# A two-layer attention and mixture-of-experts kernel: the second half moved into the first half's block, on its semaphores, with a shorter second routing

### What is the reference?

```python
xn = layernorm(x)
s = L0_attn(xn)                  # 16 heads of 8, relative bias, projection, layer norm
g = silu(L0_ffn(xn))             # top-1 of 8 experts, 512 hidden, gelu
x = x + s * g
xn = layernorm(x)
s = L1_attn(xn)                  # one head of 128, rotated q and k, softmax * 0.9**|n-m|
# L1_ffn: top-2 of 8 experts and one shared expert, each (x W1) * silu(x W3) @ W2, 256 hidden
logits = (xn @ Wr) / sqrt(128)
idx = top_k(logits + rb, 2);  w = softmax(logits[idx])
g = silu(sum_k w_k * expert[idx_k](xn) + shared(xn))
x = x + s * g
```

### Which lines change?

1. **One block.** The second half's engine functions are no longer a block of their own: `second(...)` returns them, and each is called behind the middle's (`tensor_m(pe)`, then `tensor_2(pe)`, and so on). The meeting of all engines between the halves is gone. In its place stand single waits: `sh_up` on the middle's reads of its bank, `sh_down` on its last results, `weights` on the logits, the scatters on `placed` (1 and 2, one count for each choice's positions), SyncE on `owned` (the experts of the tiles).
2. **Reused semaphores.** Most of the second half's semaphores are the first half's own, taken in order (`again`). So they have to be cleared first: SyncE clears the set in the middle as before, a drain behind it increments `cleared`, and TensorE waits for it before `up(0)`. The middle's semaphores are not cleared any more.
3. **Reused memory.** Its buffers lie over the first half's (head stacks, parts, expert weights, fill buffers); its banks are the first half's 8.
4. **Second routing.** The router's result is scaled and biased in one step, and ScalarE keeps the logits (`keep_logits`); the mask is one add; counts are copied behind a zero, so that their running sum excludes the own tile; totals are one reduce; starts one fused step; the last minimum writes integers. 13 operations to the mask in place of 15 and 18 behind it in place of 23, and two memsets ahead of the wait for the router.
5. **Ranks** go to a bank of their own (`p_r`) and stand before `down(2)`, not `down(3)`.
6. **Scatter pace**: four for each scored batch in place of three.
7. **Row order.** An id is now p * 32 + t, so a partition's tokens are neighbours in `tok0` and `tok1`, and slots are loaded two neighbours to a partition. Loads of y and of the mix read pieces of 2 KB in place of 512 B, those of slots (in both expert stages) 1152 B in place of 576 B.

```diff
@@ class Sems
+    def clear(self, sp, cleared):
         for one in self.all:
             sp.sem_clear(one)
+        sp.drain().then_inc(cleared, 1)
+
+    def again(self):
+        left = iter(self.all)
+        return lambda: next(left)
@@ middle, sync
-            sp.dma_start(y[r][:], D["tok0"][GT * P * g:GT * P * (g + 1), :].rearrange("(t p) d -> p t d", p=P)
+            sp.dma_start(y[r][:], D["tok0"][0:B * S, :].rearrange("(p t) d -> p t d", p=P)[:, GT * g:GT * (g + 1), :]
                          ).then_inc(y_in[r], 16)
         for name in ("x_ok", "xn_ok", "prod_ok", "turned"):
             sp.wait_ge(s[name], 1)
-        before_it.clear(sp)
         sp.wait_ge(s["tables_in"], 48)
+        before_it.clear(sp, s["cleared"])
@@ middle, up
         if i == 0:
             pe.wait_ge(s["tables_in"], 48)
+            pe.wait_ge(s["cleared"], 1)
@@ middle, tensor
-            if i == 3:
+            if i == 2:
                 rank(pe)
@@ middle, scalar
+    def keep_logits(act):
+        act.wait_ge(s["sel_ok"], 1)
+        act.activation(R.logits[:].rearrange("p t e -> p (t e)"), p_g[:, 0:E * NT], ACT.Copy, scale=SCALE1
+                       ).then_inc(s["logits_ok"], 1)
         read_up(act, 0)
+        keep_logits(act)
@@ middle, vector
-        step(dve.tensor_scalar(R.logits[:], p_g[:, 0:E * NT].rearrange("p (t e) -> p t e", e=E), SCALE1, None,
-                               ALU.mult))
-        step(dve.tensor_tensor(sel[:], R.logits[:], R.rb[:].unsqueeze(1).to_broadcast(per_tile), ALU.add))
+        dve.scalar_tensor_tensor(out=sel[:], in0=p_g[:, 0:E * NT].rearrange("p (t e) -> p t e", e=E), scalar=SCALE1,
+                                 in1=R.rb[:].unsqueeze(1).to_broadcast(per_tile), op0=ALU.mult, op1=ALU.add
+                                 ).then_inc(s["sel_ok"], 1)
...
-        step(dve.tensor_tensor(chosen[:], R.pick[0][:], R.pick[1][:], ALU.add))
-        dve.tensor_copy(mask_bf[:].rearrange("p e t -> p t e"), chosen[:]).then_inc(s["mask_ok"], 1)
+        dve.tensor_tensor(mask_bf[:].rearrange("p e t -> p t e"), R.pick[0][:], R.pick[1][:], ALU.add
+                          ).then_inc(s["mask_ok"], 1)
...
-        step(dve.tensor_copy(total[:, 0:1], upto[:, 0, NT - 1:NT]))
-        step(dve.tensor_tensor(total[:, 1:E], upto[:, 1:E, NT - 1], upto[:, 0:E - 1, NT - 1], ALU.subtract))
+        step(dve.tensor_reduce(total[:], counts, X, ALU.add))
...
-        step(dve.tensor_tensor(start[:], ends[:], tiles[:], ALU.subtract))
-        step(dve.tensor_scalar(start[:], start[:], float(SLOTS), None, ALU.mult))
-        step(dve.tensor_tensor(start[:, 1:E], start[:, 1:E], upto[:, 0:E - 1, NT - 1], ALU.subtract))
+        step(dve.scalar_tensor_tensor(out=start[:], in0=ends9[:, 0:E], scalar=float(SLOTS), in1=upto[:, :, 0],
+                                      op0=ALU.mult, op1=ALU.subtract))
-        step(dve.tensor_tensor(slot[:], slot[:], count[:], ALU.subtract))
@@ first_half, each engine
             tensor_m(pe)
+            tensor_2(pe)
@@ first_half, gpsimd
-            pool.iota(ids_of(R, range(NT)), [[P, NT], [0, 1]], base=0, channel_multiplier=1)
+            pool.iota(ids_of(R, range(NT)), [[1, NT], [0, 1]], base=0, channel_multiplier=NT)
@@ second_half -> second, sync
+        sp.wait_ge(ms["owned"], 1)
         for i in range(ahead):
             load_w(sp, i)
-            sem.clear_old(sp)
@@ gpsimd
-                if n >= 2 * n_own and (n - 2 * n_own) % 3 == 0:
-                    pool.wait_ge(s["scored"], min((n - 2 * n_own) // 3 + 1, FIRST))
+            if n >= 2 * n_own and (n - 2 * n_own) % 4 == 0:
+                pool.wait_ge(s["scored"], (n - 2 * n_own) // 4 + 1)
+        pool.wait_ge(ms["xn_ok"], NT)
+        pool.wait_ge(ms["placed"], 1)
...
+        pool.wait_ge(ms["placed"], 2)
@@ tensor
     def sh_up(pe, i):
         n, u = i - own[0], i % 2
+        if n < 2:
+            pe.wait_ge(ms["read_ok"], 2 * (SHARED0 - 1 + n))
     def sh_down(pe, i):
+        if n < 2:
+            pe.wait_ge(ms["y_ok"], SHARED0 - 1 + n)
@@ vector, weights
+        dve.wait_ge(ms["logits_ok"], 1)
```

More of the change, by code:

```diff
@@ L310, in vector @@
[L310 to L313 removed]
+        step(dve.tensor_copy(count1[:, 1:E * NT + 1], p_r[:, E * NT:2 * E * NT]))
+        step(dve.tensor_tensor_scan(flat(upto[:]), count1[:, 0:E * NT], R.zeros[:], 0.0, ALU.add, ALU.add))
@@ new lines, in second, with load_w @@
+    first_sent, second_sent = sem.pair("h1_first_sent"), sem.pair("h1_second_sent")
+    w_in = [again() for r in range(ahead)]
+    x_ready = [again() for r in range(ahead)]
+    sent = [sem(f"h1_sent{r}") for r in range(ahead)]
+    top_in = [again() for r in range(TOPS)]
+    own = range(SHARED0, SHARED)
+    n_own = len(own)
+    first, rest = range(0, FIRST), range(FIRST, B)
+    def load_w(sp, i):
+        r = i % ahead
+        e = sp.value_load(R.tile_expert[0:1, i:i + 1], min_val=0, max_val=E - 1)
+        wait_if(sp, s["down_ok"], i - ahead + 1)
+        sp.dma_start(w[r], D["W"][1][e, :, :]).then_inc(w_in[r], 16)
@@ new lines, in store, with sync @@
+    def store(sp, b):
+        sp.dma_start(D["out"][S * b:S * (b + 1), :].rearrange("(t p) d -> p t d", p=P),
+                     R.x[:, 2 * b:2 * b + 2, :]).then_inc(s["out_done"], 16)
+    def sync(sp):
+        sp.wait_ge(ms["owned"], 1)
+        for i in range(ahead):
+            load_w(sp, i)
+        for half in range(2):
+            sp.wait_ge(second_sent[half], 16 * (NT // 2))
+        for i in range(ahead - 2):
+            load_x(sp, i)
+        for i in range(tiles):
+            if i + ahead < tiles:
+                load_w(sp, i + ahead)
+            if ahead - 2 <= i + ahead - 2 < tiles:
+                load_x(sp, i + ahead - 2)
+        for r in range(ahead):
+            sp.wait_ge(sent[r], 32 * len(range(r, tiles, ahead)))
+        for g in range(NG):
+            load_top(sp, g)
+        for b in range(B):
+            if b in OF_DVE1:
+                sp.wait_ge(s["dve_x"], 1 + OF_DVE1.index(b))
+            else:
+                sp.wait_ge(s["pool_x"], b + 1)
+            store(sp, b)
+        sp.wait_ge(s["out_done"], 16 * B)
@@ new lines, in tensor, with sh_gate @@
+    def tensor(pe):
+        sh_up(pe, own[0])
+        for i in own:
+            if i + 1 in own:
+                sh_up(pe, i + 1)
+            sh_down(pe, i)
+        attend(pe, first)
+        turn(pe, 0)
+        turn(pe, 1)
+        up(pe, 0)
+        for i in range(tiles):
+            if i + 2 < tiles:
+                turn(pe, i + 2)
+            if i + 1 < tiles:
+                up(pe, i + 1)
+            down(pe, i)
+        attend(pe, rest)
+    def sh_gate(act, i):
+        n, u = i - own[0], i % 2
+        act.wait_ge(s["sh_up"], n + 1)
+        wait_if(act, s["sh_hid"], n - 1)
+        act.activation(pre[u].rearrange("p c s -> p (c s)"), ph[u][1][:], ACT.Silu).then_inc(s["sh_pre"], 1)
@@ new lines, in read_scores, with scalar @@
+    def read_scores(act, batches):
+        lo, hi = batches[0], batches[-1]
+        read_v(act, lo)
+        for b in batches:
+            exponent(act, b)
+            if b > lo:
+                read_turned(act, b - 1)
+            if b < hi:
+                read_v(act, b + 1)
+            if b > lo:
+                out(act, b - 1)
+        read_turned(act, hi)
+        out(act, hi)
+    def scalar(act):
+        for i in own:
+            sh_gate(act, i)
+        for n in range(2):
+            act.wait_ge(s["diff_ok"], n + 1)
+            act.activation(R.weight[n][:], top_logit[n], ACT.Exp).then_inc(s["exps"], 1)
+        read_scores(act, first)
+        x_copy(act, 0)
+        x_copy(act, 1)
+        gate_it(act, 0)
+        for i in range(tiles):
+            if i + 2 < tiles:
+                x_copy(act, i + 2)
+            if i + 1 < tiles:
+                gate_it(act, i + 1)
+        read_scores(act, rest)
+        gate_all(act)
@@ new lines, in weights, with step @@
+    def weights(dve):
+        done = [0]
+        def step(ins):
+            done[0] += 1
+            ins.then_inc(s["steps"], 1)
+            dve.wait_ge(s["steps"], done[0])
+        dve.wait_ge(ms["logits_ok"], 1)
+        for n in range(2):
+            step(dve.tensor_tensor(hit[:], R.logits[:], R.pick[n][:], ALU.mult))
+            step(dve.tensor_reduce(top_logit[n], hit[:], X, ALU.add))
+        step(dve.tensor_tensor(best[:], top_logit[0], top_logit[1], ALU.max))
+        for n in range(2):
+            dve.tensor_tensor(top_logit[n], top_logit[n], best[:], ALU.subtract).then_inc(s["diff_ok"], 1)
@@ L1862 @@
+    return sync, tensor, scalar, gpsimd, vector
 class Second:
```

911 lines of the change are left out of this document (404 added, 507 removed).

### What does the profiler show before the change?

One profiled execution on the slowest core, in us unless ns is written; L12 is line 12 of the kernel. 1 busy time (PEld: TensorE's weight loads), 2 busy tenths in 40 slices (PEclk: granted clock), 3 DMA queues, 4 the chain that ended last, 5 costly groups with the idle time before them and its releaser, 6 DMA issues. The chain is left out here.

```text
span 726.7 us, 15498 instructions
## 1 busy us (share of the span) xinstructions
PE 624.5 (86%) x4794; PEld 518.4 (71%) x4794; DVE 448.8 (62%) x1825; ACT 373.2 (51%) x904; POOL 468.9 (65%) x591
## 2 busy tenths in 40 slices
PE   5797899999999999999995399699994999999820
PEld 3595677777777776689994287587993999999620
DVE  6537988888888788554442746446771333333696
ACT  6634677777777777634442554123553433333331
POOL 7534578988989889455554744275775466666444
PEclk9668999999999999999998559799997999999965
DMA  8552535454444445157774300421112578773534
GB/s 256 165 163 102 181 132 156 152 179 133 139 150 155 154 162 189 58 181 234 234 236 140 86 1 1 154 94 41 55 50 85 154 236 246 230 244 100 142 115 116
DMA packets 85888, 105.42 MB, mean 145 GB/s; under 512 B 9584, under 2 KB 66160, under 8 KB 85808
## 3 DMA queue, kind: packets, MB, share of 16 engines
q1 hardware_dynamic: 75168, 77.84, 36.1%
q0 software_dynamic: 7616, 17.32, 6.9%
q10 hardware_dynamic: 3024, 9.29, 3.4%
HBM read 69.43 MB, written 34.98 MB: 144 GB/s over the span
## 5 line engine op out<-in xcount | busy, mean ns | idle before, releaser
L1442 POOL DMA_INDIRECT tok<-h_y_out,h_x_in x78 | 74.6, 957 | 47.0 <-DVE h_y_out L1748 34.8
L922 DVE CUSTOM_DVE_ANT_0 a_high<-a_p_s,f_shared 128x256 f32<-128x256 f32 x168 | 70.1, 417 | 33.4 <-PE a_p_s L588 32.4
L1435 POOL DMA_INDIRECT slots<-k_xn,k_pos x64 | 63.8, 997 | 39.2 <-issue 13.7
L1741 DVE TENSOR_TENSOR h_hid<-h_k,h_pre 128x512 f32<-128x512 f32 x39 | 27.0, 691 | 82.4 <-ACT h_pre L1653 82.4
L831 ACT ACTIVATE a_prob_more<-a_p_t 128x384 f32<-128x384 f32 x128 | 61.8, 498 | 30.7 <-PE a_p_t L602 30.5
L1196 POOL TENSOR_TENSOR a_high<-a_high,a_top 128x768 f32<-128x768 f32 x42 | 61.6, 1467 | 24.6 <-DVE a_top L922 23.6
L587 PE MATMUL a_p_s<-a_kst,a_qst 72*128 72x256 bf16 x256 | 73.3, 288 | 3.1 <-DVE a_top L922 2.2
L1525 PE MATMUL h_k<-h_x_t,h_w 128*128 128x256 f32 x312 | 74.8, 383 | 0.0
L1242 POOL DMA_INDIRECT tok<-a_fill,a_e_ids x46 | 44.3, 963 | 43.3 <-DVE a_fill L1128 34.2
L1525 PEld LDWEIGHTS h_k<-h_x_t,h_w 128*128 128x128 f32 x312 | 57.1, 193 | 6.3
L588 PE MATMUL a_p_s<-a_kst,a_qst 72*128 72x128 bf16 x256 | 57.8, 226 | 0.0
(11 more groups left out here) (273 smaller groups left out, 1863.7 us busy)
## 6 DMA issues: line engine op xcount, KB each, us to landing
h_w<-in_W SPq DMA_DIRECT2D x39, 384.0 KB, 3.2
a_e_w<-in_W SPq DMA_DIRECT2D x23, 514.0 KB
a_kst<-parts SPq DMA_DIRECT2D x32, 288.0 KB
a_qst<-parts SPq DMA_DIRECT2D x32, 288.0 KB
slots<-a_fill ACTq DMA_DIRECT2D x21, 432.0 KB, 6.2
parts<-a_part SPq DMA_DIRECT2D x32, 192.0 KB
h_x_in<-slots SPq DMA_DIRECT2D x39, 144.0 KB, 3.2
h_top<-tok SPq DMA_DIRECT2D x16, 256.0 KB, 3.5
```

The source lines that it names most:

```text
L922: dve.tensor_tensor_reduce(out=out[:, x, :], in0=p_s[n % banks][:, cols], in1=bias_q[:, h, at], scale=1.0, scalar=-3.0e38, op0=ALU.add, op ...
L1435: pool.indirect_dma_start(D["slots1"], bass.IndirectOffsetOnAxis(ap=R.pos[n][:, t:t + 1], axis=0), R.xn[:, t, :], None).then_inc(done, 16)
L1442: pool.indirect_dma_start(D["tok1"], bass.IndirectOffsetOnAxis(ap=x_in[r][:, k, P:P + 1].bitcast(I32), axis=0), y_out[r][:, k, :], None).t ...
```

### How long did it take before?

| what | value |
|---|---|
| runs | 734.0, 728.35, 728.5 us, median 728.5 |
| profiled execution | 729.18 us |
| its span, first to last instruction | 726.7 us |
| mean granted TensorE clock | 0.91 of full |
| TensorE matmuls busy | 624.5 us, 86% |
| VectorE, GpSimd, ScalarE busy | 448.8, 468.9, 373.2 us |

### Faster or slower?

Change in run time: -1.1%.

The changed kernel took 721.56 us (median of 4 runs, 719.98 to 723.76), the kernel before 730.51 in the same session (4 runs, 728.35 to 734.0): ratio 0.989, interval 0.986 to 0.992, so 9.0 us or 1.2% faster. A second session with 6 runs gave 719.56 against 731.56, ratio 0.984 (0.980 to 0.987). The forecast was 718.0 in a range of 713.5 to 723.6.

The account below looks back on a forecast made before the run. TensorE bounds from 565 us, VectorE the end; winnable were TensorE's standstills between 391 and 565 us. Boundary 8.2, pace 2.0 and row order 0.3 sum to 10.5 us, giving 718.0 from 728.5; range 713.5 to 723.6.

Parts of the forecast that it names:

- The boundary: Between the halves: TensorE's first down projection of the second half starts at 459.3 in place of 467.5, 8.2 us sooner.
- part 1: Block boundary removed: engines had met behind VectorE's routing end at 459.44; TensorE now goes straight on, 8.2 us gained.
- Rival D: At the boundary: VectorE's chain ends after 461 us, only 2 to 4 us won, 725.5; chance inside rival A's 0.14.
- VectorE's chain: Second routing: 18 operations in place of 23, done at 454.6 to 456.7, hidden by 1.6 to 3.7 us.
- The clears: Before up(0): TensorE's new wait for SyncE clearing 90 semaphores costs nothing, with 16.5 us of cover.
- The step: GpSimd's last 43 scatter steps: 1.32 us each, bounded below by 1.26, setting the pace alone at four per batch.
- rival A: Scatters beside busy VectorE get dearer, 1.45 us per step, time 723.6; chance 0.14 with mixtures and rival D.
- The pace by itself: Before the turned token rows: four scatters per scored batch in place of three gain 2.0 us.
- The clock behind the pause: After the wait for token rows: clock loss left as it is; a shorter pause might gain 0 to 1.2 us.
- Rival B: Pause before token rows nearly closes, steps of 1.26 us and clock kept: 14.8 us gained, 713.7; chance 0.14.
- The order of rows: Loads of y, tok1 and slots in longer pieces: 0.3 us gained, bounds -0.5 and 0.8.
- rival C: The mix's tok1 reads from places 16 KB apart fall to 100 GB/s, time 738, slower than before; chance 0.04.

Follow-up runs that it names:

- experiment 5: Also before_rank2: kernel before, with the rank products ahead of down(2) in place of down(3); 729.94 us against 729.3, ratio 1.000.
- experiment 6: Changed kernel with the rank products back ahead of down(3); 718.89 us against 729.3 for the kernel before, ratio 0.986.
- experiment 3: Changed kernel with three scatters per scored batch in place of four; 721.95 us against 731.56 for the kernel before, ratio 0.987.
- experiment 4: Also no_pace: changed kernel with no scatter pace at all; 711.62 us against 731.56 for the kernel before, ratio 0.974.
- drain_all: Changed kernel plus GpSimd's drain behind its last middle product, TensorE's first second-half up projection waiting for it; 727.34 us, ratio 0.997 to the kernel before.
- drain_pool: Changed kernel plus the same GpSimd drain, with no other engine waiting for it; 721.80 us, ratio 0.987 to the kernel before.
- experiment 2: Changed kernel with the old row order; 719.79 us, ratio 0.986 to before. Its dip: first half's last product and up projections at the clock's lower level.
- before_no_pace: Kernel before with GpSimd's 64 scatters unpaced; 723.44 us against 729.3, ratio 0.990.
- before_last5: Kernel before with rank products ahead of down(2) and the middle's last tile product on VectorE in place of GpSimd; 727.24 us against 730.06, ratio 0.996.
- after_again: Changed kernel run again with no edit; 719.56 us against 731.56 for the kernel before, ratio 0.984.
- pace5: Changed kernel with five scatters per scored batch in place of four; 719.92 us against 730.06 for the kernel before, ratio 0.986.

### Why was the prediction right, and where it was not?

**The boundary, 8.2 us: right in size, wrong in cause.** Measured 8.4 at the first down projection ("up" 6.0 sooner, the 16 up projections 3.46 us for 3.5 forecast). The step that failed is the wait: part 1 has VectorE's routing end at 459.44 "and all engines meet behind it", and it was GpSimd's drain, until 461.4, that they waited for. The size came out because it was taken from TensorE's own idle time and not from VectorE's end. Had the prediction been asked for the kernel of experiment 5, it would have promised 2 to 2.7 us, and there are none. The earlier rank was worth nothing in the old kernel (experiment 5) and nothing measurable in the new (6): what paid was that nobody waits for GpSimd's drain. The shorter chain was never run alone. In the profiles it takes 9.40 us for 9.86, where five operations less at 0.43 each would give about 2; as experiment 6 uses up the cover, it may be worth some 0.5 us with the late rank (an estimate from these rows). Rival D, that VectorE's chain decides, is out by 6 and 7.

**VectorE's chain.** Forecast to end between 454.6 and 456.7; it ended 46.55 us from the mark, in the old count at 456.0. The lengthened steps were four and not three (0.73, 1.47, 0.64 and the last step's 0.36 us, where steps of the same shape took 0.29, 0.61, 0.19 and 0.17). Cover forecast 1.6 to 3.7, measured 2.2.

**The clears at nothing: right.** The first up projection of the middle stays at +25.11 (before +25.12); SyncE's drain takes 7 ns at 421.9, 16.5 us ahead of it.

**The step, 1.32 us: right.** 56.95 us measured for 43 steps with the two renamings, 57.5 forecast. So rival A (1.45) didn't happen: 38 of the 44 scatters take 0.95 to 1.00 us, beside the attention as at the end, and six take 1.05 to 1.46. Last scatter +136.67, forecast 546.9 less 409.48 = 137.4; from there to the turn 4.44, forecast 4.54. The pace by itself was booked at 2.0 and is 2.5 (experiment 3).

**The clock behind the pause: mis-sized, and its sign.** Booked between 0 and +1.2; it was -0.8. The pause became shorter (4.04 for 5.24) and yet the clock fell to its lower level in it, as the 3.62 us of the up projection show. Rival B is what remains once the pause is gone altogether (experiment 4), and needed another edit.

**The order of rows: 0.3 booked, 0.1 to 0.2 measured,** inside the bounds. VectorE's mix had 10.00 of 10.00 us busy, and its last row came 10.3 us sooner from the mark, as everything did, so the 16 KB steps of rival C cost nothing that can be seen. The rates in the earlier trace rows had the loads apart, and y's load has so little on the path that neither order can be seen. The Trainium skill's line rate from 512 B on ("DMA: Bandwidth & Descriptors", Specifications) would make this part 0; the measured wait lies between that and the 0.3 booked.

**The sum.** 10.2 us of forecast for the boundary and the pace, 11.0 at the turn, 10.2 at the end. That the end agrees to the tenth is partly luck: the boundary and the pace gave 0.8 us more than forecast, and the clock took 0.8 back. The two sessions' medians gave 9.0 and 12.0; the forecast of 10.5 lies between them, and the first median is 3.6 us above the predicted time. Of that 2.0 are the base: the forecast subtracts from 728.5, and the kernel before had 730.51 in the session of the result. The other 1.6 are of the size by which the changed kernel's two medians differ, 721.56 and 719.56.

**What the prediction missed to ask:** whether the pace is worth anything. It priced four against three per batch, with the step as limit, and left the first 20 scatters where they were. They were worth 4.5 us by the profiles and 7.9 by the medians, against 2.5 for four per batch in place of three.

### What carries over to other kernels?

Where all engines meet, read each engine's own drain and its duration, not which engine computed last: the one that holds the others may have nothing left to compute. A pace that keeps a queue from flooding has to be tried against none at all, with the length of the neighbouring stage beside it; here that stage was 87.4 us long with it and without. And compare profiles from a landmark ahead of the change, as the stretch in front of it may differ by more than the change is worth.

### What did the runs show of the hardware that was not expected?

**GpSimd's drain is slow.** 8.09 to 8.10 us in the four kernels with the block and 8.33 in drain_all and drain_pool, counted from the start of the 128x512 product ahead of it (1.27 and 1.50 us), so 6.8 us behind it. VectorE's took 17 ns, SyncE's 7, ScalarE's 0.41 with its last copy, TensorE's 1.15 with its last product. All six of GpSimd's stood behind such a product; what one costs behind other work, and what it does in the 6.8 us, no run shows. The Trainium skill ("VectorE: DVE Perf Modes", The DRAIN you can't avoid) says that the drains which the runtime puts ahead of and behind a kernel take about 12 ns on all five engines. Those are not the drains of these rows, which stand inside the kernel; VectorE's and SyncE's are of that size here, and GpSimd's is not.

**A pause costs clock a second time, 80 us later.** From the first down projection of the second half to the end of the attention it is 87.43 to 87.45 us in all nine kernels in which TensorE goes straight on, the four with the dip of experiment 2 among them, and 88.9, 89.1, 89.5, 89.1 and 89.5 in the five in which it stood 3.0 to 5.8 us at the boundary (before, before_rank2, before_no_pace, drain_all, before_last5). The work is the same; the granted clock of the last 15 us of it is 1.00 in all nine of the former and 0.83 to 0.89 in the latter. drain_all differs from the changed kernel in the drain and TensorE's wait for it alone, and drain_pool has the drain without the wait and takes 87.44, so the pause brings it about. Why the clock should fall there, in a stretch with short waits that both have, stayed open.

**The granted clock differs between executions of the same program.** The same 12 up projections took 2.75 to 2.86 us in five of the kernels without a pause and 3.8 to 4.0 in four; after_again, no_pace and pace5 have the same program ahead of them and fall on both sides. In the nine profiles with one program up to the mark it is 0.82 to 0.88 over the first 125 us, and the mark moves by 5.2 us. The Trainium skill ("TensorE: Matmul & The Clock Gate", What's actually happening) says that one kernel shows different numbers of slow matmuls at its start from run to run; these runs agree.
